# Zero products in other places, a direct third attention for the last graph, and new queue orders in a four-layer graph network

**Trace summary.** How to read it: one execution, slowest core, us unless ns; L and a number is a source line. 1 busy time by engine, 2 the same in 40 slices (tenths; PEclk the granted TensorE clock), 3 DMA queues, 4 the chain that set the end, 5 groups by cost and what they waited for, 6 DMA issues and landing times.

```text
span 134.1 us, 2700 instructions; the slowest of 8 cores (131.5 to 134.1 us)
## 1 busy us (share of the span) xinstructions
PE 122.3 (91%) x787; PEld 91.5 (68%) x787; DVE 114.7 (86%) x387; ACT 92.0 (69%) x223; POOL 53.4 (40%) x95
## 2 busy tenths in 40 slices
PE   6999999999999999999999999999998897888710
PEld 2389564679579975999898978777686754645210
DVE  6736279997999999999999989589789997999991
ACT  4002279999999889969832596765699678999300
POOL 2000408406003892095076276914341634182341
PEclk9995599999999999999999999999999999999985
DMA  4699971000000000000000000000000000001012
GB/s 128 178 287 232 329 234 45 5 0 0 2 0 5 0 0 0 7 0 2 0 5 0 0 0 0 10 0 0 0 0 0 0 5 0 0 0 39 7 39 78
DMA packets 4574, 5.49 MB, mean 41 GB/s; under 512 B 336, under 2 KB 3920, under 8 KB 4560
## 3 DMA queue, kind: packets, MB, share of 16 engines
q1 hardware_dynamic: 4560, 5.32, 13.8%
HBM read 4.79 MB, written 0.52 MB: 40 GB/s over the span
## 4 chain that ended last, share of the span: by engine, by line
PE 79%; DVE 8%; ACT 7%; issue 3%; POOLq 1%; DVEq 0%; POOL 0%; ACTq 0%
PE bank L538 22%; PE bank L525 11%; PE bank L550 6%; PE bank L577 5%; DVE Wt L960 3%; ACT Wt L725 3%; PE bank L486 3%; PE bank L650 3%; PE bank L508 3%; PE bank L622 3%; PE bank L568 3%; PE bank L594 3%; PE bank L456 3%; PE bank L559 3%; PE bank L475 2%
## 5 line engine op out<-in xcount | busy, mean ns | idle before, releaser
L725 ACT ACTIVATE Wt<-bank,minus_E,E 128x256 f32<-128x256 f32 x96 | 46.1, 578 | 0.4 <-PE bank L508 0.2
L960 DVE SCALAR_TENSOR_TENSOR Wt<-Wt,E,limit 128x256 f32<-128x256 f32 x96 | 44.3, 524 | 0.1
L538 PE MATMUL bank<-G,Wt 128*128 128x129 f32 x256 | 31.8, 276 | 0.0
L538 PEld LDWEIGHTS bank<-G,Wt 128*128 128x128 f32 x256 | 30.3, 191 | 1.6 <-issue 1.1
L525 PE MATMUL bank<-Wp,xT 128*128 128x512 f32 x32 | 16.8, 624 | 0.0
L982 DVE SCALAR_TENSOR_TENSOR zsum<-bank,rden,zsum 128x128 f32<-128x128 f32 x56 | 15.5, 343 | 0.3
L1159 POOL TENSOR_TENSOR row_R<-row_R 40x256 f32<-40x256 f32 (+1 forms) x6 | 4.7, 787 | 18.6 <-ACT row_R L697 18.6
L681 ACT COPY G<-bank 128x512 f32<-128x512 f32 x16 | 9.4, 602 | 2.1 <-PE bank L525 2.0
L508 PE MATMUL bank<-row_R,select 72*128 72x256 bf16 x48 | 9.1, 277 | 0.7 <-POOL row_R L1162 0.6
L622 PE MATMUL bank<-Wt,V 128*64 128x256 f32 x64 | 9.2, 390 | 0.2 <-DVE Wt L960 0.2
L1127 POOL TENSOR_TENSOR x_twice<-zsum,x_twice 128x256 f32<-128x256 f32 x3 | 3.1, 1030 | 14.6 <-ACT zsum L742 14.6
(11 more groups left out here) (143 smaller groups left out, 239.7 us busy)
## 6 DMA issues: line engine op xcount, KB each, us to landing
adjT<-adjT SPq DMA_DIRECT2D x4, 256.0 KB, 10.0
late_sb<-late SPq DMA_DIRECT2D x1, 833.0 KB, 12.2
rows_sb<-row_pack SPq DMA_DIRECT2D x1, 704.0 KB, 10.4
xT<-xT SPq DMA_DIRECT2D x4, 128.0 KB, 6.9
fpw_sb<-fpw SPq DMA_DIRECT2D x1, 512.0 KB, 7.1
x_in<-x SPq DMA_DIRECT2D x4, 128.0 KB, 11.3
out<-x SPq DMA_DIRECT2D x4, 128.0 KB, 1.8
fold_sb<-fold SPq DMA_DIRECT2D x1, 320.0 KB, 3.4
```

Source lines behind the costliest of these rows:

```text
L538: mm = pe.matmul(out_bank[:, k:k + GV], Wt[p][:, m, h, n * P:(n + 1) * P], G[p][:, m, h, :], start=m == 0, stop=m == NB - 1)
L725: nc.scalar.activation(weight_buffer[s][p][:, m, h, :], bank(g, f"spread{s}", c)[:, k * N:(k + 1) * N], ACT.Relu, scale=E[s][p][:, m, h:h ...
L960: nc.vector.scalar_tensor_tensor(out=w, in0=w, scalar=E2[s][p][:, m, h:h + 1], in1=limit[g][:, m, :], op0=ALU.add, op1=ALU.min).then_inc(s ...
```

**Starting point.**

| what | value |
|---|---|
| time, median of 3 runs | 136.02 us (135.93 to 136.14) |
| time of the profiled execution | 135.84 us |
| its span, slowest core (3) | 134.1 us |
| spans of the 8 cores | 131.5 to 134.1 us |
| PE busy | 122.3 us (91%) |
| DVE busy | 114.7 us (86%) |
| ACT busy | 92.0 us (69%) |
| POOL busy | 53.4 us (40%) |
| mean granted TensorE clock, core 3 / core 1 | 0.957 / 0.971 |

**Reference program.**

```python
x = _layernorm(x + _L0_gnn_ref(x, adj, ...))   # 8-head attention, sigmoid
x = _layernorm(x + _L1_gnn_ref(x, adj, ...))   # adj @ x, two-layer MLP with relu
x = _layernorm(x + _L2_gnn_ref(x, adj, ...))   # adj @ x, MLP with RMS norm and silu
x = _layernorm(x + _L3_gnn_ref(x, adj, ...))   # 4-head attention
...
def _L3_gnn_ref(x, adj, W, a):
    h = jnp.einsum('bni,io->bno', x, W).reshape(B, N, H, D).transpose(0, 2, 1, 3)
    e_i = jnp.einsum('bhnd,hd->bhn', h, a1)
    e_j = jnp.einsum('bhmd,hd->bhm', h, a2)
    e = e_i[:, :, :, None] + e_j[:, :, None, :]
    e = jnp.where(e > 0, e, 0.2 * e)
    e = jnp.where(adj[:, None, :, :] > 0, e, NEG_INF)
    attn = jax.nn.softmax(e, axis=-1)
    out = jnp.einsum('bhnm,bhmd->bhnd', attn, h)
```

**Modification.** Nine zero products at the very head become four, eight are put ahead of fold_qk3 (now the first step), and those of fold_qk, rows0 and the third layer's steps are changed. Graph 3's attend3 keeps its weights stationary and streams the values with their column of ones, so that its output needs no copy and no transpose. All queues are in another order, and some steps move between VectorE and GpSimd. The parts of the order that matter here:

```diff
-DIRECT = ()
+GV3 = D3 + 1
+DIRECT = (3,)
...
     tensor="""
-        0:fold_qk 0:fold_qk3 0:rows0 0:fold_values/1 0:offsets0 0:fold_values/0 0:turn_K0 1:rows0 0:values/2 1:offsets0
-        0:values/1 0:spread0/0 2:rows0 0:spread0/1 0:fold_bias 0:values/0 0:values/3 1:values/0 2:offsets0 1:values/3
+        0:fold_qk3 0:fold_qk 0:rows0 0:offsets0 0:fold_values/1 0:fold_values/0 0:turn_K0 1:rows0 0:values/2 1:offsets0
+        0:values/1 0:spread0/0 0:fold_bias 2:rows0 0:spread0/1 0:values/0 1:values/0 0:values/3 0:spread0/2 2:offsets0
...
-        2:spread3/1 2:values3 3:values3 2:spread3/0 3:turn_K3 1:attend3 3:spread3/0 1:turn_out3 2:attend3 3:spread3/1
-        2:turn_out3 3:attend3 3:turn_out3""",
+        2:spread3/1 2:spread3/0 1:attend3 3:turn_K3 2:values3 3:spread3/0 3:values3 1:turn_out3 2:attend3 3:spread3/1
+        2:turn_out3 3:attend3""",
     vector="""
...
-        1:logits0 0:bias_terms/3 1:split0 2:kmax0 0:bias0 1:limits 0:weights0/0 2:logits0 0:weights0/1 0:weights0/2
+        0:bias_terms/3 1:logits0 2:kmax0 1:limits 0:weights0/0 0:bias0 2:logits0 0:weights0/1 3:kmax0 3:limits
...
-        3:weights3/1 2:normalise3 2:residual3 1:norm/F 2:moments/F 3:normalise3 3:residual3 3:moments/F 2:norm/F
+        1:moments/F 2:normalise3 3:weights3/1 1:norm/F 2:moments/F 3:normalise3 3:residual3 3:moments/F 2:norm/F
         3:norm/F""",
     gpsimd="""
-        0:split0 0:x_terms 2:limits 1:x_terms 0:bias_rest 2:split0 0:residual0 0:own_terms 0:rsqrt/T 3:split0 2:x_terms
+        0:split0 0:limits 1:split0 2:limits 0:x_terms 0:bias_rest 1:x_terms 2:split0 0:residual0 0:rsqrt/T 0:own_terms
...
 FILLERS = """
-    0:fold_qk=3 0:rows0=2 2:turn_K3=5"""
-HEAD_FILLERS = 9
+    0:fold_qk3=8 0:fold_qk=1 0:rows0=6 0:offsets0=5 2:spread3/1=8"""
+HEAD_FILLERS = 4
...
                     out_bank = claim(g, "attend3")
                     pe.wait_ge(sig.V3_ready, g + 1)
+                    if g in DIRECT:
+                        for h in range(H3):
+                            pe.wait_ge(sig.weight_ready[3], part_count("vector", "weights", 3, g, h))
+                            for n in range(NB):
+                                k = (n * H3 + h) * GV3
+                                for m in range(NB):
+                                    mm = pe.matmul(out_bank[:, k:k + GV3], Wt3[g % 2][:, m, h, n * P:(n + 1) * P],
+                                                   V3[g % 2][:, m, h, 0:GV3], start=m == 0, stop=m == NB - 1)
+                        mm.then_inc(sig.direct_done, 1)
+                        return
...
                 def normalise3(g):
                     p = g % 2
-                    products = bank(g, "turn_out3")[:, :].rearrange("p (k e) -> p k e", e=HALF)
+                    if g in DIRECT:
+                        products = bank(g, "attend3")[:, 0:NB * H3 * GV3].rearrange("p (k e) -> p k e", e=GV3)
+                    else:
+                        products = bank(g, "turn_out3")[:, :].rearrange("p (k e) -> p k e", e=HALF)
                     den = rden3[p][:, :, :].rearrange("p b h -> p (b h)")
-                    dve.wait_ge(sig.out3_done, g + 1)
+                    if g in DIRECT:
+                        dve.wait_ge(sig.direct_done, 1)
+                    else:
+                        dve.wait_ge(sig.out3_done, g + 1)
```

More of the change, by code:

```diff
@@ L55 @@
     tensor="""
-        0:fold_qk 0:fold_qk3 0:rows0 0:fold_values/1 0:offsets0 0:fold_values/0 0:turn_K0 1:rows0 0:values/2 1:offsets0
-        0:values/1 0:spread0/0 2:rows0 0:spread0/1 0:fold_bias 0:values/0 0:values/3 1:values/0 2:offsets0 1:values/3
-        0:spread0/2 0:spread0/3 1:turn_K0 1:values/1 3:rows0 0:attend/0 0:attend/1 1:values/2 3:offsets0 0:attend/3
-        1:spread0/1 0:attend/2 1:spread0/0 2:values/1 1:spread0/3 0:attend/4 1:spread0/2 2:values/2 2:turn_K0
-        0:attend/5 2:values/3 2:values/0 1:attend/1 1:attend/0 2:spread0/0 2:spread0/1 1:attend/2 1:attend/3
@@ L71 @@
-        2:turn_out3 3:attend3 3:turn_out3""",
-    scalar="""
[L73 to L84, removed]
@@ L85 @@
-    vector="""
-        0:qk_weights 0:bias_terms/0 0:kmax0 0:bias_terms/1 0:logits0 0:bias_terms/2 0:qk3_weights 0:limits 1:kmax0
-        1:logits0 0:bias_terms/3 1:split0 2:kmax0 0:bias0 1:limits 0:weights0/0 2:logits0 0:weights0/1 0:weights0/2
[L88 to L97, removed]
-        3:weights3/1 2:normalise3 2:residual3 1:norm/F 2:moments/F 3:normalise3 3:residual3 3:moments/F 2:norm/F
@@ new lines @@
+        0:fold_qk3 0:fold_qk 0:rows0 0:offsets0 0:fold_values/1 0:fold_values/0 0:turn_K0 1:rows0 0:values/2 1:offsets0
+        0:values/1 0:spread0/0 0:fold_bias 2:rows0 0:spread0/1 0:values/0 1:values/0 0:values/3 0:spread0/2 2:offsets0
+        1:values/3 3:rows0 0:attend/0 0:attend/1 1:turn_K0 3:offsets0 0:spread0/3 1:values/1 1:spread0/1 0:attend/2
+        0:attend/3 1:spread0/0 1:values/2 1:spread0/3 2:turn_K0 2:values/2 0:attend/4 2:values/1 2:values/3 0:attend/5
+        1:attend/0 1:spread0/2 2:values/0 1:attend/1 2:spread0/1 2:spread0/0 1:attend/2 1:attend/3 2:spread0/3
@@ new lines @@
+        1:attend/4 1:attend/5 2:spread0/2 3:values/3 3:values/2 0:aggregate1 3:values/1 3:turn_K0 3:spread0/1
+        3:values/0 2:attend/1 0:hidden1 2:attend/0 0:project1 3:spread0/0 2:attend/3 2:attend/2 2:attend/4 1:aggregate1
+        2:attend/5 1:hidden1 3:spread0/2 0:aggregate2 1:project1 3:attend/0 3:attend/1 0:hidden2/1 3:spread0/3
+        3:attend/3 3:attend/2 0:hidden2/0 3:attend/5 2:aggregate1 1:aggregate2 3:attend/4 2:hidden1 0:turn_silu/1
+        1:hidden2/1 2:project1 0:turn_silu/0 1:hidden2/0 0:project2 3:aggregate1 2:aggregate2 3:hidden1 2:hidden2/0
@@ new lines @@
+        3:project1 0:turn_x3 1:turn_silu/0 1:turn_silu/1 0:rows3 2:hidden2/1 1:project2 0:offsets3 3:aggregate2
+        0:values3 0:turn_K3 3:hidden2/1 3:hidden2/0 1:turn_x3 2:turn_silu/0 2:turn_silu/1 1:rows3 0:spread3/1
+        2:project2 3:turn_silu/1 1:offsets3 3:turn_silu/0 0:spread3/0 1:values3 3:project2 1:turn_K3 2:turn_x3
+        1:spread3/1 2:rows3 0:attend3 2:offsets3 3:turn_x3 1:spread3/0 3:rows3 0:turn_out3 2:turn_K3 3:offsets3
+        2:spread3/1 2:spread3/0 1:attend3 3:turn_K3 2:values3 3:spread3/0 3:values3 1:turn_out3 2:attend3 3:spread3/1
@@ new lines @@
+        2:turn_out3 3:attend3""",
+    scalar="""
+        0:exponentials0 0:value_weights/1 0:factors0 0:value_weights/0 0:values/2 1:exponentials0 0:values/1 0:edges0/0
+        0:edges0/1 0:values/3 0:values/0 1:values/0 0:bias_high 0:edges0/2 1:values/3 0:bias_middle 1:factors0
+        1:values/1 0:edges0/3 1:edges0/1 1:values/2 2:factors0 1:edges0/0 1:edges0/3 2:values/2 2:values/1
+        2:exponentials0 2:values/3 1:edges0/2 0:tanh0 2:values/0 2:edges0/0 2:edges0/1 3:exponentials0 0:norm/T
+        2:edges0/3 2:edges0/2 1:tanh0 3:values/3 3:values/2 0:sum1 3:factors0 3:values/1 0:relu1 3:edges0/1 3:values/0
+        1:norm/T 3:edges0/0 1:sum1 1:relu1 3:edges0/2 2:tanh0 0:sum2 3:edges0/3 0:squares/1 2:norm/T 0:squares/0 2:sum1
+        0:tanh2/1 0:tanh2/0 1:sum2 2:relu1 3:tanh0 0:silu_T/1 1:squares/1 0:silu_T/0 1:squares/0 3:norm/T 3:sum1
+        1:tanh2/1 2:sum2 1:tanh2/0 3:relu1 2:squares/0 0:x3_T 1:silu_T/0 1:silu_T/1 2:squares/1 2:tanh2/0 3:sum2
+        0:exponentials3 2:tanh2/1 0:values3 0:factors3 3:squares/1 3:squares/0 1:x3_T 2:silu_T/0 2:silu_T/1 3:tanh2/1
+        3:tanh2/0 0:edges3/1 3:silu_T/0 1:exponentials3 3:silu_T/1 0:edges3/0 2:x3_T 1:factors3 1:values3 1:edges3/1
+        0:out3_T 3:x3_T 2:exponentials3 1:edges3/0 2:factors3 3:exponentials3 2:edges3/1 2:edges3/0 1:out3_T 2:values3
+        3:factors3 3:edges3/0 2:out3_T 3:values3 3:edges3/1""",
@@ new lines @@
+    vector="""
+        0:qk_weights 0:kmax0 0:logits0 0:qk3_weights 0:bias_terms/0 0:bias_terms/1 0:bias_terms/2 1:kmax0
+        0:bias_terms/3 1:logits0 2:kmax0 1:limits 0:weights0/0 0:bias0 2:logits0 0:weights0/1 3:kmax0 3:limits
+        0:weights0/2 3:logits0 0:head_sum/0 0:weights0/3 0:head_sum/1 1:weights0/1 1:weights0/0 1:weights0/3
+        0:head_sum/2 1:weights0/2 1:head_sum/0 0:moments/T 2:weights0/0 1:head_sum/1 1:head_sum/2 2:weights0/1
+        2:weights0/3 1:moments/T 2:weights0/2 3:weights0/1 0:residual1 2:head_sum/0 0:moments/C 2:head_sum/1 0:norm/C
+        3:weights0/0 1:bias1 2:head_sum/2 3:weights0/2 2:moments/T 1:residual1 1:moments/C 3:head_sum/0 3:weights0/3
+        0:gate/1 1:norm/C 3:head_sum/1 0:gate/0 0:silu/1 3:head_sum/2 0:silu/0 3:residual0 3:moments/T 2:residual1
+        0:bias2 2:moments/C 1:gate/0 1:gate/1 2:norm/C 0:residual2 0:moments/D 1:silu/1 2:bias2 0:norm/D 1:silu/0
+        3:bias1 3:residual1 3:moments/C 0:kmax3 2:gate/0 2:gate/1 3:norm/C 0:logits3 1:residual2 1:moments/D 2:silu/0
+        1:norm/D 2:silu/1 0:split3 3:gate/1 3:gate/0 1:kmax3 3:silu/1 3:silu/0 2:residual2 1:logits3 2:moments/D
+        0:weights3/1 2:norm/D 3:residual2 3:moments/D 0:weights3/0 3:norm/D 2:kmax3 1:weights3/1 2:logits3 3:kmax3
```

(16 more changed lines are left out.)

**Estimate beforehand.** The prediction took TensorE to bound the kernel between its two ends, with VectorE running almost without a pause at the end. Its terms, 1.8 - 1.5 = +0.3 us, gave 136.3 us, range 134.5 to 137.7 us.

**After the run.** Slower: a run takes 2.9% more time than it did.

The changed kernel takes 139.74 us (median of 4 runs, 139.04 to 140.89), the kernel before 136.04 us: a ratio of 1.0287, with a 95% interval of 1.0262 to 1.0312.

What follows compares the result with a forecast made beforehand.

Steps and rivals of the forecast that it cites:

- Slower, from the head: At the kernel's head: more zero products and a wait for the key maximum together put 1.8 us on the path.
- five more zero products: At the head, ahead of the first row product: two took 0.59 us, so five more cost about 1.4 us.
- the wait on the key maximum: At the head: with first offsets ahead of folded value weights, TensorE waits 0.43 us for work it used to cover.
- The clock stays down: At the head, 8 to 16 us: granted clock 0.62 of full, its fall after the narrow products expected to remain.
- its strongest way to a faster kernel: At the head: added zero products restore full clock sooner on the slowest core; two thirds of 3.0 us regained gives 134.3 us.
- Credit of 1.5 us: Across the kernel: savings from the residual, the split and the new order, set against the head's 1.8 us.
- the residual that leaves VectorE: At the end: graph 2's last residual, 0.42 us, goes to GpSimd and counts in full; credited 0.4 us.
- a split that does: Graph 1's split, 0.42 us, and a second step like it go from VectorE to GpSimd; credited 0.6 us.
- 0.5 us for the new order: Across the queues: the new order of steps was credited with a saving of 0.5 us.
- The sign of the forecast: Whole kernel: slower by +0.3 us; chances 0.49 slower, 0.40 faster, 0.11 within 0.2%.
- The direct product hidden behind VectorE: In graph 3: the direct product takes out a copy and four transposes, mostly hidden behind VectorE; no credit given.
- The bounds: Between the ends, 24 to 60 us: TensorE bounds the kernel, busy for all 36.00 us, VectorE for 34.79.

**Why the prediction was right about slower, and wrong about how much.**

**The main cause.** The change made the kernel slower by 3.7 us (2.87% by the ratio), and most of it comes with the new order of the queues: with the old order, but all new zero products and the direct product in place, the kernel was slower by 0.61% only. The split is not exact, since the half clock at the head lasted differently on the slowest cores. The order lost time in three places. In the middle it let GpSimd's 128x256 operations run beside VectorE's attention weights, where each holds up the other: four weights operations took 3.27 us in place of 1.66, and with some of GpSimd's operations cut to 8 of 128 columns, the rest left out of the computation, they took 1.70 us and the kernel 137.89 us, 1.85 us less. (A part of this gain the change had not lost: the kernel before had a smaller collision of its own, which cost eight weights operations 0.8 us.) At the head it put the first offsets ahead of the folded value weights; with TensorE's first six steps as before, and the zero products there too, the kernel took 138.19 us, 1.55 us less. At the end it moved a division in front of the last weights and a residual to GpSimd beside them; with these two put back it took 138.36 us, 1.38 us less.

These gains are not to be added. The gains at the head and at the end overlap, because either change takes the 0.88 us that VectorE waits for the last product at half clock off the slowest core. With both put back, and GpSimd's order in the middle as well, the kernel took 137.60 us: 2.14 us less, and still 1.6 us over the kernel before, most of it in the middle, where the stretch that took 8.44 us before took 9.82 us. The 0.4 us that were won between 73 and 128 us were not followed up.

**Slower, from the head (the right mechanism, a size that was not the slowest core's).** The prediction put 1.8 us on the head: 1.4 for five more zero products (1.5 by its own row of 0.59 us for two) and the rest for the wait on the key maximum. Both were there. On the slowest core the first row product came 1.30 us later than before, and TensorE waited 0.61 us for the maximum. But the first spread product came only 1.27 us later, because the half clock ended at the same time in both kernels (16.6 and 16.7 us), so that work which the delay had pushed behind it ran at full clock: two value products took 1.02 us in place of 1.68. Of the 1.27 us, 0.80 us was left at 50 us. On cores with half clock from 8.7 to 12.2 us the first edges came 1.79 us later, close to the 1.8 us; with the old order and all the new zero products it was 0.93 us. So the zero products are about half of the price there and the order the other half. In the old order this price did not show in the time of the head's last core (20.93 us against 21.07), since no core of that execution had the half clock for more than 3.4 us, and the slowest core before had it for 6.8 us. Whether the zero products did that or chance is not shown.

**The clock stays down (right on the slowest core).** The prediction expected the fall of the clock at the head to remain. On the slowest core it did: 0.61 of full from 8 to 16 us, 0.62 before. What its strongest way to a faster kernel needed, the full clock at the head, was there on four of eight cores (granted clock 1.00 in that stretch). Yet the time is that of the slowest core, and three of those four still ended at 135.2 to 136.1 us, later than any core before: their clock fell at 126.2 to 126.5 us, and VectorE waited 0.93 to 1.33 us for the direct product.

**Credit of 1.5 us (the step that failed).** From the head's 1.8 us the prediction took 0.4 us for the residual that leaves VectorE, 0.6 us for a split that does, and 0.5 us for the new order, and so came to +0.3 us. It counted each operation moved to GpSimd as VectorE time saved. In place of a credit, the slowest core lost another 2.4 us behind 50 us (1.83 and 0.91, less the 0.37 won back). VectorE ran three instructions fewer and was busy 2.5 us longer (117.2 against 114.7 us). The residual of graph 2, 0.42 us on VectorE, took 0.87 us on GpSimd and stretched the last weights by 0.48 us (2.13 against 1.65), so that nothing was saved where the prediction had counted it in full. Graph 1's first residual, moved to GpSimd too, made VectorE wait 0.62 us. The order was credited with 0.5 us and cost about 1.8 us from 50 to 73 us. What the split was worth was not measured by itself. The sign of the forecast was partly luck: with the 0.8 us that the head in fact left at 50 us, the same credit would have made the kernel faster.

The trace before had rows of this collision. There, too, graph 1's last residual on GpSimd stretched four weights operations, to 2.14 us:

```profile
121.68 2.14 DVE L960 SCALAR_TENSOR_TENSOR Wt<-Wt,E,limit 128x256 f32<-128x256 f32 x4
121.84 0.90 POOL L1134 TENSOR_TENSOR out<-out,x 128x256 f32<-128x256 f32 x1 [1.39 <-DVE out L1059]
```

The Trainium skill, "SBUF — State Buffer", section "Who interferes with whom", says that a VectorE instruction with two SBUF inputs contends with a GpSimd instruction that reads SBUF. The trace agrees: in the changed kernel the weights, with both inputs in SBUF, went from 0.48 us to as much as 1.00 us each, while the head sums, with one input in PSUM, kept their 1.11 us for four beside the same GpSimd operations:

```profile
61.14 1.11 DVE L995 SCALAR_TENSOR_TENSOR zsum<-bank,rden,zsum 128x128 f32<-128x128 f32 x4
```

```profile
61.31 0.41 POOL L1134 TENSOR_SCALAR x_twice<-x_in 128x256 f32<-128x256 f32 x1 [1.10 <-ACT x L750]
61.68 0.72 POOL L1136 TENSOR_TENSOR x_bias<-x_in,bias 128x256 f32<-128x256 f32 x1
```

**The direct product hidden behind VectorE (true only at full clock).** The prediction saw the copy and the transposes that it saves as mostly hidden, and gave it nothing. At full clock its last part took 1.08 us and VectorE waited 0.05 us (core 7). At half clock it took 1.91 us and VectorE waited 0.88 us on the slowest core. In the old order, too, the slowest core met the half clock there and VectorE waited 1.08 us; with the end of VectorE's queue put back in the changed kernel, no core waited.

**The bounds.** TensorE was taken as what binds from 24 to 60 us, because it is busy for all 36.00 us. It was again busy for 36.00 us in the changed kernel, while the same work slipped by 1.15 us between 50 and 60 us. A full row for TensorE did not mean that TensorE set the pace.

**What to carry to other kernels.**

Before moving an operation from VectorE to GpSimd, look at what VectorE does at that moment: beside operations that read two SBUF tiles the move cost both here, and moving it by a few places only moved the collision; beside the head sums, which read PSUM, it was free. When a change touches both the zero products and the order, run the one without the other: here the old order with the new zero products lost 0.6% of the 2.9%. In a program on eight cores compare cores with the same granted clock at the same time, since a price at the head (0.93 us for the zero products in the old order) can be hidden by another clock, and look at the worst core's clock, not the mean.

**What the runs showed of the hardware.**

- GpSimd and VectorE hold up each other, and a run of VectorE instructions can keep GpSimd out: in the changed kernel one biased input took 2.47 us (24.70 us, core 0) beside four weights operations that kept their 0.48 us each; beside the head sums it took 0.72 us (61.68 us).
- A small operation of GpSimd did no harm: beside a 128x2 power of 0.92 us (58.95 us, core 0) the weights took 0.47 us each.
- In one execution of the changed kernel the half clock at the head lasted 6.8 us on one core, 3.4 us on three and did not come on four, and the spans of its cores differed by 4.4 us (132.9 to 137.3 us).
- The clock also fell at the end while products were still to come (129.2 us on core 0), and eight records that took 1.08 us at full clock took 1.91 us.
